# A rewritten prologue: filler products, gate 0 ahead of the column sums, noisy weights on a second queue, group 0 normalised by VectorE

**Profile.** The page is one execution under the profiler, slowest core; times in us unless marked ns, Lnnn a source line. Parts: engine busy times, 40 slices in busy tenths (PEclk is TensorE's granted clock), DMA queues, the critical chain, the costliest instruction groups (busy, mean ns, idle before and its releaser), DMA issues.

```text
span 246.6 us, 13782 instructions
## 1 busy us (share of the span) xinstructions
PE 224.0 (91%) x5750; PEld 170.2 (69%) x5750; DVE 185.4 (75%) x847; ACT 163.4 (66%) x474; POOL 165.6 (67%) x311
## 2 busy tenths in 40 slices
PE   3687899999999999999999999999999999998810
PEld 1344576787787878778787877878787787877710
DVE  1468766558888787977888788787878878686791
ACT  2343755777777777777777777777777767675742
POOL 7044330373977797797779779777977977754564
PEclk9999999999999999999999999999999999999975
DMA  5910221112133123313322221222133112111024
GB/s 138 292 25 23 64 66 58 40 45 66 36 77 90 53 76 78 93 42 85 82 69 65 71 74 61 77 80 77 53 85 83 54 49 56 53 47 41 16 55 96
DMA packets 26307, 17.20 MB, mean 70 GB/s; under 512 B 3459, under 2 KB 25603, under 8 KB 26245
## 3 DMA queue, kind: packets, MB, share of 16 engines
q1 hardware_dynamic: 25828, 16.12, 23.7%
q10 hardware_dynamic: 416, 0.20, 0.3%
HBM read 6.47 MB, written 4.72 MB: 45 GB/s over the span
## 4 chain that ended last, share of the span: by engine, by line
PE 86%; POOL 3%; DVE 2%; DMA 2%; issue 1%; ACT 1%; SPq 1%; POOLq 0%; DVEq 0%; ACTq 0%
PE bankVS L361 14%; PE bankN L417 13%; PE bankX L506 7%; PE bankX L513 7%; PE bankVS L472 6%; PE bankVS L496 6%; PE bankST L439 5%; PE bankX L537 5%; PE bankX L483 5%; PE bankN L402 4%; PE bankVS L454 4%; PE bankVS L366 3%; DMA wts<-in_weights 2%; PE bankVS L469 2%; POOL rn L1037 1%
## 5 line engine op out<-in xcount | busy, mean ns | idle before, releaser
L620 ACT ACTIVATE A<-bankVS 128x512 f32<-128x512 f32 x72 | 43.0, 597 | 28.4 <-PE bankVS L366 25.5
L1055 POOL TENSOR_TENSOR rn<-ve,minus_half 128x3 f32<-128x3 f32 x24 | 22.6, 942 | 48.3 <-DVE ve L806 48.3
L361 PE MATMUL bankVS<-qbd,k 64*64 64x256 f32 x576 | 45.4, 385 | 0.1
L417 PE MATMUL bankN<-vp,A 64*64 64x17 f32 x2304 | 41.1, 206 | 0.0
L417 PEld LDWEIGHTS bankN<-vp,A 64*64 64x64 f32 x2304 | 39.4, 135 | 2.0
L1060 POOL TENSOR_SCALAR xn<-h,rn 128x128 f32<-128x128 f32 x72 | 32.0, 457 | 2.5
L813 DVE TENSOR_TENSOR S<-bankST,cst 128x136 f32<-128x136 f32 x64 | 18.6, 291 | 19.6 <-PE bankST L439 19.6
L796 DVE BATCH_NORM_STATS2 stat<-h 128x6 f32<-128x128 f32 x144 | 32.1, 276 | 0.1
L1048 POOL TENSOR_SCALAR y<-h,sc,rn 128x128 f32<-128x128 f32 x59 | 29.7, 515 | 2.1
L1069 POOL TENSOR_TENSOR tt<-oc,scale 128x384 f32<-128x384 f32 x22 | 22.2, 1011 | 13.2 <-ACT oc L667 12.8
L1032 POOL TENSOR_TENSOR rr<-ms,minus_half 128x3 f32<-128x3 f32 x24 | 20.5, 853 | 6.7 <-DVE ms L852 6.7
(11 more groups left out here) (133 smaller groups left out, 512.0 us busy)
## 6 DMA issues: line engine op xcount, KB each, us to landing
qbd<-q SPq DMA_DIRECT2D x92, 48.0 KB, 2.3
result<-y SPq DMA_DIRECT2D x46, 96.0 KB, 2.3
h<-in_txt SPq DMA_DIRECT2D x32, 96.0 KB, 3.0
h<-in_txt SPq DMA_DIRECT2D x16, 64.0 KB, 2.8
pix<-in_patches SPq DMA_DIRECT2D x1, 512.0 KB, 6.9
h<-himg SPq DMA_DIRECT2D x7, 64.0 KB, 2.0
pix<-in_patches SPq DMA_DIRECT2D x1, 384.0 KB, 5.6
wts<-in_weights SPq DMA_DIRECT2D x1, 324.0 KB, 5.2
```

Source lines behind the costliest of these rows:

```text
L361: pe.matmul(sc_ps[C * half:C * half + C, hh, :], k[r][ch, x0:x0 + C], qbd[r][ch, :, x0:x0 + C], start=True, stop=False, skip_group_check=True)
L417: mm = pe.matmul(nd_ps[rows_of(half, hh), half, c0:c0 + W1E], A[j][tok, hh, h4, :], vp[r][tok, j, HB * hh + h4, :], start=False, stop=(j = ...
L620: act.activation(A[j][:, :, :, :].rearrange("p b h l -> p b (h l)"), sc_ps, ACT.Relu).then_inc(s_A, 1)
```

**Old kernel.**

| quantity | value |
|---|---|
| time, median of 3 runs | 248.72 us (248.6 to 250.04) |
| time of the profiled execution | 248.41 us |
| its span | 246.6 us |
| TensorE busy | 224.0 us (91%) |
| VectorE busy | 185.4 us (75%) |
| ScalarE busy | 163.4 us (66%) |
| GpSimd busy | 165.6 us (67%) |
| TensorE's share of the chain that ended last | 86% |
| TensorE busy from 40 to 100 us | 60.00 of 60.00 us |

**Reference program.**

```python
f = lambda e: sign(e) * sqrt(abs(e))
noisy = lambda x, w, b, sw, sb, ei, eo: x @ (w + sw * (f(eo)[:, None] * f(ei)[None, :])).T + b + sb * f(eo)
g = noisy(patches, W1_w, W1_b, W1_sw, W1_sb, eps_in1, eps_out1)
img = (g * tanh(softplus(g)) * noisy(patches, W2_w, ...)) @ W3_w.T + W3_b + pos
h = concat([img, txt], axis=1)
xn = layernorm(h)
q, k, v = split(xn @ qkv_w.T + qkv_b)
...
out = (num / den) @ out_w.T + out_b
h = h + out * rsqrt(mean(out * out) + 1e-8) * norm_scale
h = h + layer(layernorm(h))
```

**Change tried.**

- Loads: `eo` goes straight behind the columns in one tile `cols`, so the four copies into `epsv` go away. `sw12` and `w12` are issued by ScalarE, behind a load of the square root's table, instead of by SyncE.
- Roots: each of the two halves has its own semaphore step.
- TensorE: 15 products of a 128x128 tile of ones with itself come first. Then the rows product, gate 0, the first part of the column sums, inner 0, the second part of the column sums, image output 0, gates 1 and 2. Inner 1 moves behind the values of group 0.
- ScalarE's first Mish waits for the first bias alone.
- VectorE takes the statistics of tiles 1 and 2 of group 0 ahead of the image output, and normalises group 0, which GpSimd did. The constants move behind the statistics of group 1.
- Four of the six steps that split the output bias move from the prologue to the end of step 0, and the three copies of it on ScalarE to the end of step 1.

```diff
--- before.py
+++ after.py
@@ -45,7 +45,7 @@
 WTS = {"q": (0, D), "k": (D, D), "vd": (2 * D, VD), "o": (2 * D + VD, D), "w3": (3 * D + VD, D)}
 WTS_N = 4 * D + VD
 QKVD = 2 * D + VD
-COL = {n: i for i, n in enumerate(["b1", "sb1", "eo1", "b2", "sb2", "eo2", "ei1a", "ei1b", "ei2a", "ei2b"])}
+COL = {n: i for i, n in enumerate(["b1", "sb1", "b2", "sb2", "eo1", "eo2", "ei1a", "ei1b", "ei2a", "ei2b"])}
 ROW = {"o": (0, D), "w3": (D, D), "ns": (2 * D, D)}
 ROW_N = QKVD + 3 * D
 
@@ -74,9 +74,8 @@
         w12 = sb("w12", [P, 4, D])
         sw12 = sb("sw12", [P, 4, D])
         nz12 = sb("nz12", [P, 4, D])
-        cols = sb("cols", [P, len(COL)])
+        cols = sb("cols", [P, len(COL) + 2 * D])
         rows = sb("rows", [2, ROW_N])
-        eo = sb("eo", [P, 2 * D])
         minus_ones = sb("minus_ones", [P, P])
         eps_i = sb("eps_i", [P, P])
         scale = sb("scale", [P, D])
@@ -88,7 +87,7 @@
         roots = sb("roots", [P, 6 + 2 * D])
         rootn = sb("rootn", [P, 6 + 2 * D])
         noise = sb("noise", [P, 6 + 2 * D])
-        epsv = sb("epsv", [P, 6 + 2 * D])
+        epsv = cols[:, COL["eo1"]:]
         bias12 = sb("bias12", [P, 2])
         minus_half = sb("minus_half", [P, TILES])
         minus_one = sb("minus_one", [P, 1])
@@ -179,6 +178,8 @@
         s_set = sem("set_dve")
         s_root = sem("rooted")
         s_noise = sem("noisy_ready")
+        s_ib = sem("image_biases")
+        s_ones = sem("ones_written")
         s_parts = sem("parts_steps")
         s_bias = sem("bias_parts")
         s_colsum, s_wf, s_small = sem("column_sums"), sem("weights_folded"), sem("small_constants")
@@ -226,11 +227,9 @@
                 px = slice(P * p0, P * (p0 + n))
                 sp.dma_start(pix[:, :, px], patches[:, :, px]).then_inc(pix_sem[i], 16)
 
-            sp.dma_start(cols[:], cols_in).then_inc(cols_sem, 16)
-            sp.dma_start(eo[:], eo_in[0:1, :].broadcast_to([P, 2 * D])).then_inc(cols_sem, 16)
+            sp.dma_start(cols[:, len(COL):], eo_in[0:1, :].broadcast_to([P, 2 * D])).then_inc(cols_sem, 16)
+            sp.dma_start(cols[:, 0:len(COL)], cols_in).then_inc(cols_sem, 16)
             sp.dma_start(rows[:], rows_in).then_inc(rows_sem, 16)
-            sp.dma_start(w12[:], noisy_w).then_inc(n_sem, 16)
-            sp.dma_start(sw12[:], noisy_sw).then_inc(n_sem, 16)
             load_pixels(0)
             sp.dma_start(wts[:], wts_in).then_inc(wts_sem, 16)
             sp.dma_start(cst[:], cst_in).then_inc(cst_sem, 16)
@@ -323,21 +322,26 @@
                                    start=True, stop=True)
                 mm.then_inc(s_hps, 1)
 
-            pe.wait_ge(s_const, 1)
+            pe.wait_ge(s_ones, 1)
+
+            def keep_busy(n):
+                for _ in range(n):
+                    pe.matmul(bankX[:, 0:P], all_ones[:, :], all_ones[:, :], start=True, stop=True)
+
+            keep_busy(15)
             pe.wait_ge(rows_sem, 16)
             pe.matmul(bankST[:, 1, 0:3 * D], all_ones[0:2, :], rows[:, 0:3 * D], start=True, stop=True).then_inc(s_rows, 1)
+            pe.wait_ge(s_noise, 1)
+            image_gate(0)
+            pe.wait_ge(s_const, 1)
             pe.matmul(sum_ps, all_ones[0:2, :], rows[:, 3 * D:], start=True, stop=False)
+            pe.wait_ge(s_noise, 2)
+            image_inner(0)
             pe.wait_ge(wts_sem, 16)
             pe.matmul(sum_ps, minus_ones[:, :], wts[:, 0:QKVD], start=False, stop=True).then_inc(s_colsum, 1)
-            pe.wait_ge(s_noise, 1)
-            image_gate(0)
-            pe.wait_ge(s_noise, 2)
-            image_inner(0)
             image_h(0)
             image_gate(1)
             image_gate(2)
-            image_inner(1)
-            pe.wait_ge(cst_sem, 16)
 
             def scores(g, j):
                 T = TILES * g + j
@@ -537,9 +541,11 @@
                     mm = pe.transpose(xqk_ps[:, P * j:P * j + P], k[g % GROUPS][:, P * j:P * j + P], cst_of["ident"])
                 mm.then_inc(s_ktps, 1)
 
+            pe.wait_ge(cst_sem, 16)
             turn_x(0)
             make_q(0)
             make_v(0)
+            image_inner(1)
             make_k(0)
             pe.wait_ge(s_parts, 2)
             image_inner(2)
@@ -591,8 +597,12 @@
 
         @block.scalar
         def _(act):
+            act.preload_act_table_set("sqrt_and_others")
+            act.dma_start(sw12[:], noisy_sw).then_inc(n_sem, 16)
+            act.dma_start(w12[:], noisy_w).then_inc(n_sem, 16)
             act.wait_ge(s_root, 1)
             act.activation(roots[:, :], roots[:, :], ACT.Sqrt)
+            act.wait_ge(s_root, 2)
             act.activation(rootn[:, :], rootn[:, :], ACT.Sqrt).then_inc(s_root, 1)
             act.preload_act_table_set("mish")
             def mish(i):
@@ -608,7 +618,7 @@
                     ins = act.activation(bias_o[rw, :], part[i][rw, :], ACT.Copy)
                 ins.then_inc(s_bias, 1)
 
-            act.wait_ge(s_noise, 2)
+            act.wait_ge(s_ib, 1)
             mish(0)
             mish(1)
             mish(2)
@@ -683,7 +693,6 @@
             copy_ktok(0)
             copy_x(1)
             relu_scores(0, 0)
-            output_bias()
 
             for c in STEPS:
                 n, a, e = c + 1, c + 2, c - 2
@@ -714,6 +723,8 @@
                 if 0 <= e:
                     act.wait_ge(s_oc, e + 1)
                     square(e, oc[e % GROUPS], (1, 2)).then_inc(s_osq, 1)
+                if c == 1:
+                    output_bias()
             copy_turned(NEXT_LAST)
             normalise_out(LAST - 4)
             act.wait_ge(s_osq, NEXT_LAST)
@@ -746,16 +757,12 @@
                 ins.then_inc(s_set, 1)
                 dve.wait_ge(s_set, steps[0])
 
-            dve.tensor_copy(epsv[:, 0:1], col["eo1"])
-            dve.tensor_copy(epsv[:, 1:2], col["eo2"])
-            dve.tensor_copy(epsv[:, 2:6], cols[:, COL["ei1a"]:COL["ei1a"] + 4])
-            link(dve.tensor_copy(epsv[:, 6:], eo[:, :]))
-            dve.tensor_scalar(roots[:, :], epsv[:, :], 0.0, None, ALU.max)
-            dve.tensor_scalar(rootn[:, :], epsv[:, :], -1.0, 0.0, ALU.mult, ALU.max).then_inc(s_root, 1)
-
-            dve.wait_ge(s_root, 2)
+            dve.tensor_scalar(roots[:, :], epsv, 0.0, None, ALU.max).then_inc(s_root, 1)
+            dve.tensor_scalar(rootn[:, :], epsv, -1.0, 0.0, ALU.mult, ALU.max).then_inc(s_root, 1)
+            dve.wait_ge(s_root, 3)
             link(dve.tensor_tensor(noise[:, :], roots[:, :], rootn[:, :], ALU.subtract))
             dve.wait_ge(n_sem, 32)
+
             def noisy_weights(layer):
                 eo_row = noise[:, 6 + D * layer:6 + D * layer + D]
                 for kt in range(2):
@@ -766,13 +773,15 @@
                 own = slice(2 * layer, 2 * layer + 2)
                 dve.tensor_tensor(w12[:, own, :], w12[:, own, :], nz12[:, own, :], ALU.add).then_inc(s_noise, 1)
 
+            def image_bias(layer):
+                b = COL["b1"] + 2 * layer
+                return dve.scalar_tensor_tensor(bias12[:, layer:layer + 1], noise[:, layer:layer + 1], cols[:, b + 1:b + 2],
+                                                cols[:, b:b + 1], ALU.mult, ALU.add)
+
             noisy_weights(0)
-            for layer in range(2):
-                bias_cols = cols[:, COL["b1"] + 3 * layer:COL["b1"] + 3 * layer + 2]
-                dve.scalar_tensor_tensor(bias12[:, layer:layer + 1], noise[:, layer:layer + 1], bias_cols[:, 1:2],
-                                         bias_cols[:, 0:1], ALU.mult, ALU.add)
+            image_bias(0).then_inc(s_ib, 1)
             noisy_weights(1)
-
+            link(image_bias(1))
             dve.wait_ge(s_rows, 1)
             dve.wait_ge(cst_sem, 16)
             link(dve.tensor_tensor(pos_b[:, :], cst_of["pos"], row_ps["w3"], ALU.add))
@@ -822,11 +831,13 @@
                 dve.tensor_copy(neg_b[:, :], cst_of["neg"])
                 dve.tensor_scalar(eps_i[:, :], cst_of["ident"], DEN_EPS, None, ALU.mult).then_inc(s_small, 1)
 
-            def split_output_bias():
+            def read_rows():
                 dve.tensor_copy(scale[:, :], row_ps["ns"])
                 dve.tensor_copy(part[0][:, :], row_ps["o"]).then_inc(s_parts, 1)
                 dve.wait_ge(s_parts, 1)
                 dve.tensor_tensor(rest[0][:, :], row_ps["o"], part[0][:, :], ALU.subtract).then_inc(s_parts, 1)
+
+            def split_output_bias():
                 dve.wait_ge(s_parts, 2)
                 dve.tensor_copy(part[1][:, :], rest[0][:, :]).then_inc(s_parts, 1)
                 dve.wait_ge(s_parts, 3)
@@ -835,8 +846,12 @@
                 dve.tensor_copy(part[2][:, :], rest[1][:, :]).then_inc(s_parts, 1)
 
             image_u(0)
+            dve.wait_ge(s_hload[0], loaded(0))
+            for j in (1, 2):
+                dve.bn_stats(stat[0][:, j, :], h[0][:, j, :])
             image_out(0, h[0][:, 0:1, :])
             dve.wait_ge(s_himg, 1)
+            dve.bn_stats(stat[0][:, 0, :], h[0][:, 0, :]).then_inc(s_stat, 1)
 
             def ahead_moments(a):
```

(26 more changed lines are left out.)

**Estimate beforehand.** Bound by one serial chain up to the first steps, then by TensorE. Gains of 2.8 us to the first turn, minus 0.7, plus 0.8, minus 0.2, net 2.7 us: 246.0 us, range 244.4 to 247.8.

**Outcome.** The edit saved 0.87% of the run time.

The changed kernel takes 247.60 us (median of 20 runs, 245.88 to 249.77) where the kernel before takes 250.06 us (median of 20, 247.88 to 251.83). The ratio is 0.9913, 95% interval 0.9884 to 0.9941: faster by 0.87%, about 2.2 us. The medians are over all runs, the ratios over those within 1.5% of the fastest run of the same kernel, so a ratio is not always that of two medians.

A forecast was written before the change was run, and what follows sets the result against it.

The forecast's parts named there:

- Gate 0 (the first image product) at 9.1 us instead of 10.55, hence the image output 1.4 us earlier: Prologue, TensorE: gate 0 put first starts near 9.1 us instead of 10.55; gain to the image output about 1.4 us.
- The fillers cure the slow start: Prologue, TensorE: early products need 4.3 ns a column against 1.84 later; the fillers should cure this; no gain of its own.
- Statistics off the chain, 0.45 us: Behind the image output of group 0: two of three statistics move off the chain, gaining about 0.45 us.
- VectorE normalises in 0.6 us instead of 1.52, 0.9 us: Normalisation of group 0, ahead of the first turn: about 0.6 us on VectorE instead of 1.52, a gain of 0.9 us.
- Inner 1 between values and keys, minus 0.7: TensorE: inner product 1, 1.45 us long, moves where only some 0.7 us is free, a loss of 0.7 us.
- Bias copies off ScalarE, plus 0.8: ScalarE's chain: the last of three bias copies holds up the next values until 28.17 us; moving them gains 0.8 us.
- The split inside step 0, minus 0.2: Step 0, VectorE: splitting the output bias there delays the state copies, a loss of 0.2 us.
- Noisy weights 0.7 us late on their second queue: Prologue loads: the noisy weights come about 0.7 us late, sharing the transfer engines with the other loads.
- the prediction's way to a loss: Prologue: noisy weights land near 9 us, gates 1 and 2 wait for pixels, late bias work adds half a microsecond: 249.2 us.
- 2.8 us to the first turn: Prologue up to group 0's transposition on TensorE: the summed gain of earlier image output, statistics and normalisation, 2.8 us.

**Why the prediction had the direction right, a little too much gain, and the wrong parts.**

The prediction was 246.0 us, 2.7 us (1.1%) under the 248.72 then known for the kernel before, and held a gain of over 1% for the likeliest outcome. Measured were 247.6 us against 250.06, the kernel before's median over 20 runs: by the ratio 2.2 us (0.87%). The direction holds and the size is near, but in part by luck: the terms of the sum are not those that make it up. Times of single steps below are starts in one profiled execution of each kernel.

The main cause of the gain is TensorE's earlier clock, which the fillers bring, and without which the rest of the change is worth nothing. Without the 15 fillers the changed kernel took 250.73 us against 250.10 of the kernel before (ratio 1.0035, interval 1.0005 to 1.0066): slower. The fillers alone, put into the kernel before, gave 249.03 us (0.9953), with the products of the first image part at full speed (0.61 us each instead of 1.06 and 0.92). Both together gave 0.9913. That the fillers are worth more with the rest of the change than alone is shown in part: without them the new order of products stands in one line at half speed, and the first image output comes at 14.44 us, 1.25 us later than in the kernel before.

- *Gate 0 (the first image product) at 9.1 us instead of 10.55, hence the image output 1.4 us earlier.* This is the step that failed. Gate 0 came even earlier, at 8.24 us (8.55 to 8.78 in the three other profiles with it ahead of the sums and no more fillers), but the image output only 0.43 us earlier (12.76 against 13.19). The prediction moved gate 0 ahead of the column sums and forgot that the sums then stand between gate 0 and the image output, with 0.96 and 1.51 us. The kernel before did the first of them from 5.5 to 7.0 us, while it waited for weights, at no cost. With the sums put back ahead of gate 0 and everything else of the change kept, the image output came at 11.68 us and the time was 247.10 us, a ratio of 0.9921: the new order earned nothing.
- *The fillers cure the slow start.* Half right, and the sum gave them no term of their own, though without them the whole gain was gone. Most of them ran at half speed themselves, 3.2 ns a column on average, until about 6 us; then TensorE had full speed to 9.6 us, and half speed again (granted clock 0.50) to 13.0, over inner 0, the second part of the sums and the image product. Four more fillers in the wait ahead of gate 0 removed that stretch and brought the image output to 12.18 us, although gate 0 started 0.77 us later. The Trainium skill's page "TensorE: Matmul & The Clock Gate" (Part 1) says that the throttled state is the default and that activity releases it. The traces agree: 1.84 ns a column once warm, 3.2 before. The table in that part of the Trainium skill's page has the clock fall again after idleness; here it fell at 9.6 us after a stretch in which the timeline has TensorE idle for only 0.32 us, so the measurement goes further than that table.
- *Statistics off the chain, 0.45 us.* Right: from the image output to the normalisation it is 2.59 us instead of 3.05.
- *VectorE normalises in 0.6 us instead of 1.52, 0.9 us.* The mechanism was right, the size off: three operations of one tile took 0.86 us, not the 0.56 of one operation on three tiles, and the time from their start to the first turn (TensorE's transposition of group 0) fell by 0.65 us, from 1.66 to 1.01. With statistics and normalisation put back alone the turn came 0.93 us later, and the kernel took 250.56 us, a ratio of 1.0012: the second part that the gain cannot do without. That is 2.5 us, of which the trace accounts for the 0.93; the rest is open.
- *Inner 1 between values and keys, minus 0.7.* Right in kind: the lead over the kernel before falls from 1.54 us at the first turn to 1.04 at the keys, 0.5 us. This was read from the two traces and not run by itself.
- *Bias copies off ScalarE, plus 0.8.* Wrong in the place. The copies ended the wait for the next values before, but the lead was 1.15 us both ahead of them (turn of group 1) and behind them (first state product), and 1.19 at the turn of group 2. The chain had another branch of the same length. Put back alone, split and copies gave 249.97 us (0.9969), and in the trace through VectorE: the three operations of the split delayed the copy of the turned tile, 2.03 instead of 1.26 us from the turn to the queries.
- *The split inside step 0, minus 0.2.* Not seen: the lead is 1.16 us at 33 us, ahead of the split (33.93 us), and still 1.08 at 223 us. It was not run by itself.
- *Noisy weights 0.7 us late on their second queue.* Too much: they were folded in by 8.18 us in the profiled execution, 0.24 us earlier than before, and 0.07 to 0.31 us later than before in the five other profiles with these loads. Gates 1 and 2 did not wait for their pixels either, as the prediction's way to a loss had it.

So 2.8 us to the first turn were forecast, 1.54 came, and 1.16 of them are left at 33 us in the profiled pair. The ratio shows 2.2 us. The difference of 1 us is not explained by any profile; it is smaller than the spread of 4 us from run to run. The profiled execution of the changed kernel loses its lead for the most part to a gap of 1.05 us near its end, which is 0.45 us in the kernel before.

**What to carry to other kernels.**

When a product is moved forward on an in-order engine, price what now stands behind it on the chain: work that filled a wait at no cost becomes a term of the sum. TensorE's speed in a prologue is read from the time per column of its own products, and a reordering made while it is still at half speed can lose what it seems to gain; first bring the clock up, and keep TensorE occupied until the real products come (four more fillers in the wait brought the image output 0.58 us earlier here). Moving work onto another engine (here the normalisation onto VectorE) can put on the chain what that engine did beside it, which then has to move too.

**What the runs showed of the hardware that was not expected.**

- The profile's granted clock reads 1.00 over the first 6 us of the changed kernel, while 15 products of 128 columns take 6.10 us, 3.2 ns a column against 1.84 later: ahead of the first change of clock the column does not tell the speed, the products do.
- In the changed kernel TensorE's clock came up at about 6 us, fell at 9.6 and came back at 13.0, with TensorE busy nearly all that time. With four more fillers ahead of gate 0, or with the column sums ahead of it, it stayed up, in one profile each.
- The 20 executions of the changed kernel have spans of 244.0 to 245.5 us where the mean granted clock was 0.980 to 0.985, and of 247.3 to 247.4 where it was 0.961 or 0.962. Much of this kernel's spread, which is larger than most terms of the prediction, goes with how long the clock is down. Not all of any spread does: of 35 executions of the kernel before, the eight with 0.980 have spans from 246.6 to 249.5.
- Near the end of seven of the eight profiles TensorE pauses for 0.45 to 1.33 us at one and the same place of its list of instructions, whatever product stands there, 1.22 to 1.49 us after a 16 KB load of instructions has ended. Where that load had ended 2.17 us ahead of the place, there was no pause.
